# Narrow products for the first batch's keys, direct key transfers, and attention products of 64 partitions

**Profiler page.** How to read it: one execution, slowest core, us unless ns; L and a number is a source line. 1 busy time by engine, 2 the same in 40 slices (tenths; PEclk the granted TensorE clock), 3 DMA queues, 4 the chain that set the end, 5 groups by cost and what they waited for, 6 DMA issues and landing times.

```text
span 175.9 us, 4063 instructions; the slowest of 8 cores (171.0 to 175.9 us)
## 1 busy us (share of the span) xinstructions
PE 150.3 (85%) x1598; PEld 123.6 (70%) x1598; DVE 125.0 (71%) x215; ACT 89.4 (51%) x149; POOL 81.7 (46%) x97
## 2 busy tenths in 40 slices
PE   7729999999997399999925998898849997997993
PEld 5527586867885398888815886787637976886892
DVE  0049069535897899997199999999999998416452
ACT  2066468934376807967237927468275659003300
POOL 8062048930008503828906706988108985750000
PEclk9975999999999789999996699999987999999999
DMA  4999991731359632259991569693424711342444
GB/s 54 265 326 318 322 344 69 193 98 67 117 72 225 189 77 46 78 125 183 243 311 28 155 157 218 137 245 109 106 78 112 202 55 61 111 109 52 167 170 174
DMA packets 16547, 27.12 MB, mean 154 GB/s; under 512 B 2768, under 2 KB 6608, under 8 KB 16528
## 3 DMA queue, kind: packets, MB, share of 16 engines
q1 hardware_dynamic: 15376, 24.89, 51.8%
q0 software_dynamic: 1152, 1.97, 4.6%
HBM read 10.60 MB, written 7.34 MB: 102 GB/s over the span
## 4 chain that ended last, share of the span: by engine, by line
issue 22%; PE 21%; DVE 18%; DMA 15%; SPq 12%; POOL 7%; ACT 2%; DVEq 0%; POOLq 0%
DMA kt_in<-k_scratch 7%; SPq L192 7%; DVE kt L696 5%; PE ps_p L363 5%; PE ps_a L363 5%; DVE weights L755 5%; DMA ot<-in_k_w_t 5%; PE ps_p L374 4%; PE ps_a L374 4%; POOL weights L863 4%; POOL xs L900 3%; DVE split L654 3%; SPq L185 2%; DVE xs L778 2%; DMA k_scratch<-ks 2%
## 5 line engine op out<-in xcount | busy, mean ns | idle before, releaser
L363 PE MATMUL ps_p<-split,wo 128*128 128x512 f32 (+1 forms) x168 | 36.8, 376 | 5.4 <-DVE split L654 3.1
L863 POOL TENSOR_TENSOR weights<-ex,inv 128x512 f32<-128x512 f32 x16 | 17.0, 1060 | 49.9 <-issue 33.0
L363 PEld LDWEIGHTS ps_p<-split,wo 128*128 128x128 f32 x168 | 29.2, 195 | 11.7 <-issue 4.1
L363 PE MATMUL ps_p<-split,wk 128*128 128x512 f32 x120 | 29.1, 396 | 0.0
L392 PE MATMUL ps_s<-kd,kt 128*32 128x128 f32 x512 | 18.6, 306 | 10.2 <-DMA kd<-kt 10.2
L546 ACT ACTIVATE pt<-weights 32x512 f32<-32x512 f32 x32 | 20.1, 628 | 11.9 <-DVE weights L755 11.7
L363 PEld LDWEIGHTS ps_p<-split,wk 128*128 128x128 f32 x120 | 22.1, 188 | 5.3 <-ACT ks L520 0.8
L392 PEld LDWEIGHTS ps_s<-kd,kt 128*32 128x32 f32 x512 | 15.8, 124 | 13.7 <-DMA kd<-kt 11.5
L535 ACT ACTIVATE ex<-ex 128x512 f32<-128x512 f32 x16 | 10.1, 631 | 26.6 <-DVE ex L729 26.6
L696 DVE COPY kt<-kt_in 128x512 f32<-128x512 f32 x16 | 14.7, 953 | 6.4 <-DMA kt_in<-k_scratch 6.2
L654 DVE SCALAR_TENSOR_TENSOR split<-oc,style,split 128x512 fp32r<-128x512 f32 (+1 forms) x20 | 13.1, 714 | 8.1 <-ACT split L476 8.1
(11 more groups left out here) (62 smaller groups left out, 219.2 us busy)
## 6 DMA issues: line engine op xcount, KB each, us to landing
out<-xs SPq DMA_DIRECT2D x16, 256.0 KB, 2.5
kd<-kt SPq DMA_DIRECT2D x28, 128.0 KB, 2.9
xs<-in_x SPq DMA_DIRECT2D x3, 1024.0 KB, 18.1
k_scratch<-ks SPq DMA_DIRECT2D x6, 512.0 KB, 3.3
kt_in<-k_scratch SPq DMA_DIRECT2D x12, 256.0 KB, 5.7
oc<-ot SPq DMA_DIRECT2D x30, 64.0 KB, 2.7
oc<-ot POOLq DMA_DIRECT2D x18, 64.0 KB, 2.8
ot<-in_k_w_t SPq DMA_DIRECT2D x4, 256.0 KB, 8.7
```

The lines of the kernel that those rows point to most:

```text
L363: last = nc.tensor.matmul(bank, w[:, a, i, P * c:P * c + P], moving, start=(i == 0 and a == d), stop=(i == C - 1 and a == 1))
L863: nc.gpsimd.tensor_tensor(prob[:, r, :].rearrange("p (n j) -> p n j", j=H), ex[:, r, :].rearrange("p (n j) -> p n j", j=H), inv[:, r, :].u ...
```

**Starting point.**

- median of 3 runs: 178.57 us (177.42 to 183.22)
- the profiled execution: 177.66 us, span 175.9 us on its slowest core
- PE busy (matmul): 150.3 us, 85%
- PEld busy (weight load): 123.6 us, 70%
- DVE, ACT, POOL busy: 125.0, 89.4, 81.7 us (71%, 51%, 46%)
- first and last scores product: at 47.4 and 136.7 us

**Computes.**

```python
def modulated_linear(x, s, aff_w, aff_b, w, b):
    style = s @ aff_w.T + aff_b
    w_mod = w[None, :, :] * style[:, None, :]
    demod = jax.lax.rsqrt(jnp.sum(w_mod * w_mod, axis=2) + EPS)
    w_mod = w_mod * demod[:, :, None]
    return jnp.einsum('bni,boi->bno', x, w_mod) + b

B, N, F = x.shape                      # 32, 512, 512; s is 32 x 256
H = 16; D = F // H                     # 16 heads of 32
kx = modulated_linear(x, s, k_aff_w, k_aff_b, k_w, k_b).reshape(B, N, H, D)
scores = jnp.einsum('bnhd,bnjd->bnhj', kx, kx) / math.sqrt(D)   # heads against heads, in each token
A = jax.nn.softmax(scores, axis=-1)
out = jnp.einsum('bnhj,bnjd->bnhd', A, kx).reshape(B, N, F)
return x + modulated_linear(out, s, o_aff_w, o_aff_b, o_w, o_b)
```

**Change tried.** Batch 0 of K is no longer split and projected as the others. Its weights, scaled by the style, are the stationary operand in pieces of 32 columns (one head) against `x` in fp32, so that the products land with (group, feature) on partitions; ScalarE and VectorE write them into `kt` with the two halves of the sum in different banks. The factors per output are brought to that layout by a small product (`turn_variance`). For batches 1 to 3, 16 transfers from SBUF to SBUF replace the way through DRAM; GpSimd instead of VectorE puts the heads side by side, and ScalarE adds most of the output biases that GpSimd added. `kd` of round 0 is written by transfers as for the others. Scores and A times V become products of 64 partitions by 64 columns, the upper and the lower half of the partitions into different banks: twice as many products. The fills of the rounds are moved by one item, and the transfers of the last batch's regrouping are shared otherwise between SP, POOL and ACT. In the core of the diff, the bodies of the transfer and bias moves are cut.

```diff
+FILLS = [[8, 9], [10, 11], [12, 13], [14, 15], [16, 17], [18, 19], [20, 21], [22, 23]]
+AFTER = FILLS[-1][-1] + 1
+SPLITS = {3: ("o", 0), 5: ("o", 1), 7: ("o", 2)}
+HEADS = {0: [4, 5, 6, 7], 2: [8, 9], 3: [10, 11], 4: [12, 13], 5: [14, 15]}
+BIASES = {3: 0, 4: 1, 6: 2}
+AV_FIRST = (4, 6)
...
-        OF_POOL = [hg for n, hg in enumerate(REGROUP) if n in (3, 6, 9, 11, 13, 15)]
-        OF_SP = [hg for hg in REGROUP if hg not in OF_POOL]
+        LAST_OF_SP = [REGROUP[0::3], REGROUP[0::2]]
+        LAST_OF_ACT = REGROUP[1::3]
+        LAST_OF_POOL = [REGROUP[2::3], REGROUP[1::2]]
...
+        def kt_dma(eng, b, hh, g):
+            dst = kt_in[32 * g:32 * g + 32, C * hh:C * hh + C, :]
+            return eng.dma_start(dst, k_rows(b)[32 * hh:32 * hh + 32, g, :, :])
...
-            def keep_k(b, n):
-                sp.wait_ge(s["proj_out"], C * b + 2 * n + 2)
-                k_store(sp, b, n).then_inc(k_stored[b], DMA)
-            def regroup_first():
-                sp.wait_ge(s["proj_out"], C)
-                for hh, g in OF_SP:
-                    first_kt_dma(sp, hh, g).then_inc(kt_landed[0], DMA)
-            def regroup_k(b):
-                sp.wait_ge(k_stored[b], 2 * DMA)
-                sp.wait_ge(s["kt_ready"], Q * b)
-                for g in range(G):
-                    kt_load(sp, b, g).then_inc(kt_landed[b], DMA)
...
+            def load_x(b):
+                sp.dma_start(xs[:, b, :, :], x_v[b].rearrange("c p n -> p c n")).then_inc(x_loaded[b], DMA)
+            def regroup_k(b, part):
+                sp.wait_ge(s["proj_out"], C * b)
+                if b > 1:
+                    sp.wait_ge(s["kt_ready"], Q * (b - 1))
+                for hh, g in K_SP[4 * part:4 * part + 4]:
+                    kt_dma(sp, b, hh, g).then_inc(kt_landed[b], DMA)
...
+            sp.wait_ge(s["proj_ps"], C)
+            load_x(2)
+            diagonal(0)
+            load_x(3)
             diagonal(1)
-            keep_k(2, 0)
+            for part in range(2):
+                regroup_k(1, part)
             diagonal(2)
-            keep_k(2, 1)
+            regroup_k(2, 0)
             diagonal(3)
-            regroup_k(2)
-            regroup_out(0)
-            keep_k(3, 0)
+            regroup_k(2, 1)
+            regroup_out(0, slice(0, 4))
...
+            def turn_variance(bank):
+                pe.wait_ge(s["turn_loaded"], DMA)
+                pe.wait_ge(s["factors_k"], 5)
+                for hh in range(HC):
+                    last = nc.tensor.matmul(bank[:, C * B * hh:C * B * hh + C * B], to_group[:, hh, :],
+                                            var_k[:, :, :].rearrange("p c b -> p (c b)"), start=True, stop=True)
+                last.then_inc(s["turned_k_ps"], 1)
...
+            def first_keys(p, half):
+                bank = bank_of(p) if half == 0 else late_bank(p)
+                for hh in range(HC):
+                    for i in range(2 * half, 2 * half + 2):
+                        if p == 0 and hh == 0:
+                            pe.wait_ge(s["wk_act"], i + 1)
+                            pe.wait_ge(x0_loaded[i], DMA)
+                        for g in range(G):
+                            last = nc.tensor.matmul(bank[32 * g:32 * g + 32, P * hh:P * hh + P],
+                                                    wk_of[:, i, P * p + D * hh:P * p + D * hh + D],
+                                                    xs[:, 0, i, P * g:P * g + P], start=(i % 2 == 0), stop=(i % 2 == 1))
+                last.then_inc(s["half_ps" if half == 0 else "proj_ps"], 1)
...
-            def scores(q):
-                k = q % Q
-                if q < 2:
-                    pe.wait_ge(s["kd_ready"], q + 1)
-                else:
-                    pe.wait_ge(s["kd_landed"], q // 2 * G * DMA)
-                if q >= 2:
-                    pe.wait_ge(s["shifted"], q - 1)
-                for u in range(OCT):
-                    for pair in range(4):
-                        tok = QT * k + 8 * u + 2 * pair
-                        last = nc.tensor.matmul(
-                            ps_s[32 * pair:32 * pair + 32, q % 2, P * u:P * u + P],
-                            kt[:, tok:tok + 2, :].rearrange("p t h -> p (t h)"),
-                            kd[:, :, PAIRS * (q % 2) + 4 * u + pair, :], start=True, stop=True)
+            def scores(r):
+                pe.wait_ge(s["kd_landed"], (r + 1) * G * DMA)
+                if r > 0:
+                    pe.wait_ge(s["shifted"], 2 * r)
+                for q in (2 * r, 2 * r + 1):
+                    for u in range(OCT):
+                        for pair in range(4):
+                            tok = QT * (q % Q) + 8 * u + 2 * pair
+                            column = 64 * (OCT * (q % 2) + u)
+                            for half in range(2):
+                                rows = slice(64 * half, 64 * half + 64)
+                                last = nc.tensor.matmul(
+                                    ps_s[32 * pair:32 * pair + 32, half, column:column + 64],
+                                    kt[rows, tok:tok + 2, :].rearrange("p t h -> p (t h)"),
+                                    kd[rows, 2 * half:2 * half + 2, PAIRS * (q % 2) + 4 * u + pair, :],
+                                    start=True, stop=True)
                 last.then_inc(s["s_ps"], 1)
...
-            def attention(q):
-                k = q % Q
-                pe.wait_ge(s["vs_ready"], q + 1)
-                pe.wait_ge(s["pt_act"], q + 1)
-                pe.wait_ge(s["pt_dve"], q + 1)
-                pe.wait_ge(s["pt_pool"], q + 1)
-                if q >= 2:
-                    pe.wait_ge(s["ot_ready"], q - 1)
-                for u in range(OCT):
-                    for g in range(G):
-                        last = nc.tensor.matmul(ps_a[32 * g:32 * g + 32, q % 2, P * u:P * u + P],
-                                                vs[:, OCT * k + u, 32 * g:32 * g + 32], pt[:, q % 2, g, u, :],
-                                                start=True, stop=True)
+            def attention(r):
+                pe.wait_ge(s["vs_ready"], 2 * r + 2)
+                pe.wait_ge(s["pt_act"], 2 * r + 2)
+                pe.wait_ge(s["pt_dve"], 2 * r + 2)
+                pe.wait_ge(s["pt_pool"], 2 * r + 2)
+                if r > 0:
+                    pe.wait_ge(s["ot_ready"], 2 * r)
+                elif r == 0:
+                    pe.wait_ge(s["factors_o"], 3)
+                for q in (2 * r, 2 * r + 1):
+                    for u in range(OCT):
+                        n = OCT * (q % 2) + u
+                        for g in range(G):
+                            for half in range(2):
+                                rows = slice(64 * half, 64 * half + 64)
+                                last = nc.tensor.matmul(
+                                    ps_a[32 * g:32 * g + 32, half, 64 * n:64 * n + 64],
+                                    vs[rows, OCT * (q % Q) + u, 32 * g:32 * g + 32],
+                                    pt[rows, g // 2, 2 * n + g % 2, 64 * half:64 * half + 64],
+                                    start=True, stop=True)
                 last.then_inc(s["av_ps"], 1)
-            warm_up(ps_s[:, 1, :])
-            style_k(ps_v[:, 0, :])
-            project_first(0)
-            pe.wait_ge(s["factors_k"], 2)
+            warm_up(ps_s[:, 1, :], 4)
+            style_k(ps_v[:, 0, :], 0)
+            warm_up(ps_s[:, 1, :], 9)
+            first_keys(0, 0)
+            style_k(ps_v[:, 0, :], 1)
+            first_keys(1, 0)
+            pe.wait_ge(s["factors_k"], 4)
             pe.wait_ge(s["wk_squared"], C)
             partial_rows(ps_v[:, 1, :], C, style_sq[:, 0, :, :], wk_sq)
-            project_first(1)
+            first_keys(2, 0)
             sum_parts(1, C, ex[:, 0, :], ps_s[:, 0, :], "var_k_ps")
-            project_first(2)
-            project_first(3)
-            pe.wait_ge(s["aff_o_loaded"], DMA)
-            partial_rows(ps_v[:, 0, :], SC, cond, aff[:, 1, :, :])
+            first_keys(3, 0)
+            turn_variance(ps_s[:, 1, :])
+            first_keys(0, 1)
+            first_keys(1, 1)
+            first_keys(2, 1)
+            pe.wait_ge(s["factors_k"], 9)
+            first_keys(3, 1)
+            style_o(ps_a[:, 0, :])
             projection(C)
-            sum_parts(2, SC, ex[:, 1, :], ps_s[:, 1, :], "style_o_ps")
             projection(C + 1)
             pe.wait_ge(s["factors_o"], 2)
             pe.wait_ge(s["wo_squared"], C)
-            partial_rows(ps_v[:, 1, :], C, style_sq[:, 1, :, :], wo_sq)
+            partial_rows(ps_a[:, 1, :], C, style_sq[:, 1, :, :], wo_sq)
             projection(C + 2)
-            sum_parts(3, C, ex[:, 0, :], ps_s[:, 0, :], "var_o_ps")
-            pe.wait_ge(s["factors_o"], 3)
+            sum_parts(2, C, rows_o[:, :], ps_a[:, 0, :], "var_o_ps")
             projection(C + 3)
-            projection(2 * C)
             for r in range(ROUNDS):
-                scores(2 * r)
```

(210 more changed lines are left out.)

422 lines of the change are left out of this document (212 added, 210 removed).

**After the run.** Run time went down by 6.1%.

| | before | after |
|---|---|---|
| median | 178.0 us (177.04 to 183.22, 4 runs) | 166.95 us (166.15 to 167.82, 4 runs) |
| ratio | | 0.9393, 95% interval 0.9322 to 0.9464: faster |
| to the first scores product | 46.2 us | 47.7 us |
| from there to the end of the last A times V | 99.5 us | 89.3 us |
| from there to the end of the span | 28.6 us | 26.4 us |

The last three lines are medians over the 8 cores, read from each core's timeline of TensorE, and so are the times of the rounds further down. In some executions of a kernel some cores show a lower granted clock and take longer; the ratios leave these out. The gain lies in the 8 rounds: 10.2 us. The front lost 1.5 us, the tail gave 2.2 us.

The account below looks back on a forecast made before the run. The prediction took TensorE's order of work to bound the front and TensorE or VectorE the rounds. It summed 178.6 + 1.6 (front) - 10 (rounds) - 2.5 (tail) = 167.7, forecasting 168.0 us, range 159 to 184 us.

Parts of the forecast that it names:

- The front, +1.6 us: Up to the first scores: 512 narrow instructions take 15.6 us where 48 fp32r products took 12; first scores near 49 us.
- The rounds, -10 us, near 89 us: The 8 rounds: copies leaving VectorE save about 2 us a round and most of 10.2 us of waits; 99 to 89 us.
- The products "equal or a little cheaper": Scores and A times V in the rounds: streamed columns halve, number doubles; cost taken as equal or a little lower.
- The tail, -2.5 us: After the rounds: serial transfer issues, 7% of the chain, are shared by three queues; -2.5 us.
- The rival, 188 us: In the rounds: weight loads limit narrow products, 128 at 26 ns taking 3.4 us, not 1.95; chance of slower by over 2%: 0.25.

**Why the prediction was right, and where its reasons were off.**

The forecast was 168.0 us, the measured time 166.95 us. The main cause of the 11 us is that the keys of batches 1 to 3 no longer go through DRAM; without that, the rest of the change as it stands gains nothing. With the way through DRAM alone put back, the changed kernel took 180.5 us in place of 166.95, and with products of all 128 partitions 181.1 us in place of 165.6. The 8 rounds grew by 12.5 and 15.2 us, the scores again waiting 12.6 and 13.2 us for the diagonal transfers, which write `kd`. Those are copied from the key tile `kt`, and through DRAM in batch 1 they were issued 5.9 us later (15.7 against 9.8 us after the start of the key transfers, with products of 128 partitions). The kernel before had such waits of 10.2 us, 4.08 of them for a diagonal that stood in SP's queue right behind the loads from DRAM. The loss exceeds the gain because it is the price of the detour in the new order of issues, where all of it is on SP and the store begins later, so the parts don't add up to 11.

The transfers don't do it alone. Put into the old kernel they gave 4.0 us (174.65 us). With the queue order of the new kernel as well, the time was 177.6 us; some cores had clocks near 0.86, but on the two at 0.97 to 0.98 too the rounds took 97.8 us, no less than the 97.1 with the transfers alone. The wait for the diagonals shrank from 9.3 to 1.3 us, and A times V waited 7.3 us for the softmax instead. VectorE's relief is the smaller part: its copies put back cost 4.6 us, in part pauses inside the narrow calls, and with products of 128 partitions about 3 us of the rounds. Nor does it explain why the wait for the softmax went: with the copies back on VectorE and products of 128 partitions that wait is at most 1.5 us, and the rounds take 91.3 us, 6 us less than in the old kernel with direct transfers. VectorE still has 82.3 us to do there, against 87.0. What else differs and can be seen in the diff is the order of work. The old kernel runs A times V right behind the scores of a round, the new one in five of seven rounds only behind a projection, which gives the softmax time; and the key tile is filled two or three rounds ahead. None of this was tried by itself, so that these 6 us come from the order is argued, not shown.

- **The front, +1.6 us.** The forecast was that narrow first products at the rate of the old score products take 15.6 us and that the first scores come at 49 us. They took 15.4 us (3.9 + 4.1 + 3.7 + 3.7), and the scores came at 49.7 us on the profiled core; over the cores the front grew by 1.5 us. What the old front would do in the new kernel was not tried.
- **The rounds, -10 us, near 89 us.** Measured -10.2 us and 89.3 us. The reason was off: taking the copies into the key tile from VectorE was to take "most of the 10.2 us that scores waited" with them. With the copies back on VectorE and products of 128 partitions the waits of TensorE for the diagonals were only 0.9 to 1.4 us (cores 0 to 5); it is the direct transfers that keep them away. The copies are worth 3 to 4 us of the 10. The prediction gave the way through DRAM half a sentence and no term of its own, and the order of work none, so that the 10 us came out is in part luck.
- **The products "equal or a little cheaper".** The calls of scores and A times V went from 1.95 to 1.48 us, and this bought nothing: with products of 128 partitions put back the kernel took 165.64 us. TensorE then fills 85.4 of the 88.6 us of the rounds, near its work as forecast; with the narrow ones it has 6 us less work and idles more, in waits of 4.2 us for the diagonals and in pauses within its calls. In the old kernel the narrow products alone made the time 2.3% longer (180.96 and 182.74 us against 177.55).
- **The tail, -2.5 us.** Measured -2.2 us, and -2.8 to -2.9 us in the five variants of the new kernel. That it comes from the shared issues was not tried by itself.
- **The rival, 188 us.** It was that the weight loads would limit the narrow products, and needed 26 ns for each. 128 loads took 1.32 us, 10.3 ns each. That the loads for the two halves of the partitions overlap is the likely reason; no run separates it from a load of half the size that is just shorter. The Trainium skill, TensorEngine Tiling (Array Packing), Key Properties, says that different tiles can load weights and multiply in parallel; the trace fits that, without proving it.

**What to carry to other kernels.**

When a product waits for a transfer, follow what that transfer was cut from: here a store to DRAM and a load back stood two steps ahead of the wait, and a copy engine one step ahead. Where the order on each engine is fixed, taking one wait away can bring out the next: here the wait for `kd` went from 9.3 to 1.3 us, and one of 7.3 us for the softmax took its place. So undo each part in the finished kernel as well as adding it to the old one, and expect the two answers to differ. A product that is shorter by the clock of its call is worth only what the next limit leaves, and here twice as many instructions came with pauses of their own.

**What the runs showed of the hardware.**

Narrow calls are 128 products and 128 weight loads in 1.48 us, and TensorE pauses inside them where the trace shows no engine that it waits for. The places are fixed in the program: with the keys through DRAM the scores of round 3 break after 95 of 128 products on all eight cores, for 0.88 to 4.01 us, and in the changed kernel at the same place on the profiled core (0.31 us). In the pause of 4.01 us, from 84.84 to 88.85 us, the transfers of 86 to 87 us (queue, kind: packets, MB, share) hold one of instructions:

```profile
DMA packets 10, 0.03 MB, mean 27 GB/s; under 512 B 4, under 2 KB 4, under 8 KB 9
...
q8 instruction: 1, 0.02, 6.9%
q1 hardware_dynamic: 9, 0.01, 5.6%
```

The changed kernel has 24 such packets with 0.39 MB, so 16 KB each, with products of 128 partitions 16, the kernel before 13. That TensorE runs out of instructions until a block lands is thus argued from the traces; no run isolates it, the queue doesn't say which engine a packet is for, and the one shown is done near 86.4 us, 2.4 us before the products go on. The Trainium skill, Runtime: NRT & Kernel Launch, Instruction fetch mechanics, gives blocks of 16 KiB or 256 instructions, and says that the fetch is hidden behind the issue of instructions. The packets bear out the 16 KB. In these calls, which use up 256 instructions in 1.48 us, pauses of 0.2 to 4.6 us stand on the profiled cores; if they are the fetch, it isn't hidden here.

A second thing not expected: the copy from A times V, of the same 128 by 512 elements, took ScalarE 1.12 us with the new order of its elements and 0.58 us with the old, 8.7 us over 16 copies. ScalarE, busy for 73.6 of the 89.1 us of the rounds, seems to have had the room; that was not tried by itself.
